# Second attention: heads searched in pairs, two of four score tiles by lists of 16 masked on ScalarE and GpSimd

### What does this kernel compute?

```python
B, N, DIM = (4, 256, 256)          # 16 images in all
H, DH, ORDER = (16, 64, 3)
TOPK = int(0.25 * N)               # 64
scores = jnp.einsum('bhid,bhjd->bhij', q, k) * SCALE
scores = scores + jnp.einsum('bhid,ijd->bhij', q, rel_k)
top_vals = jax.lax.top_k(scores, TOPK)[0]
threshold = top_vals[..., -1:]
scores = jnp.where(scores < threshold, -jnp.inf, scores)
attn = jax.nn.softmax(scores, axis=-1)
v_curr = v
for i in range(ORDER):
    a_v = jnp.einsum('bhij,bhjd->bhid', attn, v_curr)
    if i == 0:
        a_v = a_v + jnp.einsum('bhij,ijd->bhid', attn, rel_v)
    v_curr = a_v
    res = res + alphas[i][None, :, None, None] * v_curr
```

### What does the change do?

The loops over heads become loops over pairs of heads, so VectorE works on four tiles at once. The two tiles of the second head keep the eight rounds. The two tiles of the first head, the chains, take their 64 largest in four bursts of 16: a search, one replacement, a second search. After each of the first three bursts ScalarE compares the tile of exponentials with the exponential of the sixteenth value found (Sign, with a sum of the signs along the row), and GpSimd multiplies exponentials and signs into `left`, in which the taken ones are negative; the next burst searches `left`. Bursts of the two chains alternate. GpSimd turns the sums of signs into marks on the ranks that don't count, and VectorE takes the limit of a chain's row from its lists by one addition with a minimum (`limits`). Selection compares exponentials with that limit in the chain tiles and scores with the threshold in the others. Points and the other work of the second attention are placed anew on all queues, and the writes and reads of the relative band go out once a pair.

```diff
+STRICT = -(1.0 + 2.0 ** -22)
+VOID = 4.0
+TAKEN = -2.0
+HOPS = 3
+CHAINS = ((0, 0), (0, 1))
+BURSTS = [(r % 2, r // 2) for r in range(2 * (HOPS + 1))]
...
-            work = ssb("work", [P, NT, T])
+            work = ssb("work", [P, 2 * NT - len(CHAINS), T])
             top = ssb("top", [P, 2, NT, ROUNDS, 8])
             nmax1 = ssb("nmax1", [P, 2, NT])
+            side = ssb("side", [P, len(CHAINS), T])
+            left = ssb("left", [P, len(CHAINS), T])
+            topE = ssb("topE", [P, len(CHAINS), HOPS + 1, 2, 8])
+            tally = ssb("tally", [P, len(CHAINS), HOPS + 1])
+            rank2 = ssb("rank2", [P, len(CHAINS), HOPS + 1, 16])
+            void = ssb("void", [P, len(CHAINS), HOPS + 1, 16])
+            limit = ssb("limit", [P, len(CHAINS)])
...
+                    def keep_left(h, r):
+
+                        c = BURSTS[r][0]
+                        pool.wait_ge(side_ready, HOPS * len(CHAINS) * (h // 2) + r + 1)
+                        pool.tensor_tensor(left[:, c, :], probs1[:, (h + CHAINS[c][0]) % SLOTS, CHAINS[c][1], :],
+                                           side[:, c, :], ALU.mult).then_inc(left_ready, 1)
+
+                    def void_ranks(h):
+
+                        pool.wait_ge(side_ready, HOPS * len(CHAINS) * (h // 2 + 1))
+                        if h:
+                            pool.wait_ge(limit_ready, len(CHAINS) * (h // 2))
+                        pool.tensor_tensor(
+                            void[:, :, :, :].rearrange("p c k i -> p (c k) i"),
+                            rank2[:, :, :, :].rearrange("p c k i -> p (c k) i"),
+                            tally[:, :, :].rearrange("p c k -> p (c k)").unsqueeze(2)
+                            .to_broadcast([P, len(CHAINS) * (HOPS + 1), 16]), ALU.subtract).then_inc(void_steps, 1)
+                        pool.wait_ge(void_steps, h // 2 + 1)
+                        pool.tensor_scalar(void[:, :, :, :], void[:, :, :, :], 0.5, VOID, ALU.is_ge, ALU.mult)\
+                            .then_inc(void_ready, 1)
...
                         negate(0)
+                        negate(1)
                     for h in range(H1):
                         for p in range(4 * h, 4 * h + 4):
-                            if h % 2 == 0 and p == 4 * h + 1:
+                            q = p % 8
+                            if now is not None:
+                                if 1 <= q <= HOPS * len(CHAINS):
+                                    keep_left(p // 8 * 2, q - 1)
+                                if q == ROUNDS - 1:
+                                    void_ranks(p // 8 * 2)
+                            if q == 2:
                                 for g in n.pairs(h):
                                     low(g)
+                            if p == 4 and now is not None:
+                                if old is not None:
+
+                                    pool.wait_ge(av_ps, 1)
+                                pool.tensor_copy(v1[:, :, :], v1_next).then_inc(v1_moved, 1)
                             if nxt is not None:
                                 for k, at in enumerate((NORM0, NORM1, NORM3)):
                                     if p == at:
@@ -841,24 +900,20 @@
                                     pool.wait_ge(rs0_ready, (k - 1) // 2)
                                     scale0(k - 3)
                                     scale0(k - 2)
-                            if h % 2 and p == 4 * h + 2:
-                                for j in n.makes(h):
-                                    rel_add(2 * j)
-                                    rel_add(2 * j + 1)
+                            for j in n.makes(h):
+                                if q in (6, 7):
+                                    rel_add(2 * j + q - 6)
                             if old is not None and p == ADD1:
                                 pool.wait_ge(stats_end, 1)
                                 pool.tensor_tensor(rstd_e[:, :], vareps_e[:, :], mhalf[:, :], ALU.pow)\
                                     .then_inc(rstd_end_ready, 1)
-                        if now is not None:
-                            scale(h)
-                            if h + 1 < H1:
-                                negate(h + 1)
-                        if h == 0 and now is not None:
-                            if old is not None:
-
-                                pool.wait_ge(av_ps, 1)
-                            pool.tensor_copy(v1[:, :, :], v1_next).then_inc(v1_moved, 1)
                         if h % 2:
+                            if now is not None:
+                                scale(h - 1)
+                                scale(h)
+                                if h + 1 < H1:
+                                    negate(h + 1)
+                                    negate(h + 2)
...
+                    for h in range(0, H1, 2):
+                        p = 4 * h
+                        point(p)
+                        for g in n.pairs(h):
                             probs_over(2 * g)
-                        for g in second:
+                        for j in n.makes(h):
+                            qk1(j)
+                        point(p + 1)
+                        for j in n.makes(h):
+                            rel(j)
+                        for g in n.pairs(h):
+                            probs_over(2 * g + 1)
+                        point(p + 2)
+                        for g in n.pairs(h):
+                            band_over(g)
+                        point(p + 3)
+                        for g in n.pairs(h):
+                            order(g, 0)
+                        point(p + 4)
+                        for j in n.makes(h):
+                            front(j)
+                        for g in n.pairs(h):
                             av_over(g, 0)
-                        point(4 * h)
-                        for j in n.makes(h):
-                            if h % 2 == 0:
-                                qk1(j)
-                        for g in first:
-                            probs_over(2 * g + 1)
-                        for g in second:
+                        point(p + 5)
+                        for g in n.pairs(h):
                             order(g, 1)
-                        point(4 * h + 1)
-                        for j in n.makes(h):
-                            if h % 2:
-                                front(j)
-                        for g in first:
-                            band_over(g)
-                        for g in second:
+                        point(p + 6)
+                        for g in n.pairs(h):
                             av_over(g, 1)
-                        for j in n.makes(h):
-                            if h % 2 == 0:
-                                rel(j)
-                        point(4 * h + 2)
-                        for g in first:
-                            order(g, 0)
-                        for g in second:
+                        point(p + 7)
+                        for g in n.pairs(h):
                             order(g, 2)
-                        point(4 * h + 3)
...
+                    def split(h, r):
+
+                        c, k = BURSTS[r]
+                        x, t = CHAINS[c]
+                        act.wait_ge(list_ready, (HOPS + 1) * len(CHAINS) * (h // 2) + r + 1)
+                        if k == 0:
+                            if h:
+                                act.wait_ge(p1_ready, h)
+                            act.activation(topE[:, c, 0, :, :], top[:, x, t, 0:2, :], ACT.Exp,
+                                           bias=nmax1[:, x, t:t + 1]).then_inc(list0_ready, 1)
+                            act.wait_ge(list0_ready, len(CHAINS) * (h // 2) + c + 1)
+                        act.activation(side[:, c, :], probs1[:, (h + x) % SLOTS, t, :], ACT.Sign, scale=STRICT,
+                                       bias=topE[:, c, k, 1, 7:8], accum_out=tally[:, c, k + 1:k + 2])\
+                            .then_inc(side_ready, 1)
...
+                    for h in range(0, H1, 2):
+                        p = 4 * h
                         if now is not None:
                             exp1(h)
-                        point(4 * h)
+                        split_next(h, 0)
+                        point(p)
+                        for g in n.pairs(h):
+                            probs_leave(2 * g)
                         for j in n.makes(h):
-                            if h % 2 == 0:
-                                qk_out(j)
-                        for g in first:
+                            qk_out(j)
+                        if now is not None:
+                            exp1(h + 1)
+                        point(p + 1)
+                        split_next(h, 1)
+                        for j in n.makes(h):
+                            rel_leave(2 * j)
+                        for g in n.pairs(h):
                             probs_leave(2 * g + 1)
```

(229 more changed lines are left out.)

10 lines of the change are left out of this document (3 added, 7 removed).

### What did one profiled run look like?

The page is one execution under the profiler, slowest core; times in us unless marked ns, Lnnn a source line. Parts: engine busy times, 40 slices in busy tenths (PEclk is TensorE's granted clock), DMA queues, the critical chain, the costliest instruction groups (busy, mean ns, idle before and its releaser), DMA issues. The chain is left out here.

```text
span 4105.1 us, 65598 instructions
## 1 busy us (share of the span) xinstructions
PE 2939.5 (72%) x17976; PEld 1947.6 (47%) x17976; DVE 3611.2 (88%) x14848; ACT 1878.2 (46%) x5687; POOL 1407.1 (34%) x2517
## 2 busy tenths in 40 slices
PE   0477777877777777777777777777777777765455
PEld 0344554555555545545555555555554555543222
DVE  7539999999999999999999999999999999999212
ACT  0235454555545454545455554545454555543100
POOL 0114343343434343434334343434333434433001
PEclk9878888898888888888889888888888888887676
DMA  6012222222222222222222222222222222222499
GB/s 199 26 38 80 84 74 83 82 81 80 86 74 84 88 77 83 82 82 76 83 82 78 84 86 74 82 90 71 89 79 85 74 85 72 88 84 87 139 379 315
DMA packets 362022, 396.17 MB, mean 97 GB/s; under 512 B 88851, under 2 KB 350518, under 8 KB 359734
## 3 DMA queue, kind: packets, MB, share of 16 engines
q1 hardware_dynamic: 357046, 387.78, 29.3%
q10 hardware_dynamic: 4608, 4.20, 0.3%
HBM read 202.62 MB, written 189.27 MB: 95 GB/s over the span
## 5 line engine op out<-in xcount | busy, mean ns | idle before, releaser
L1513 DVE MAX8 top<-work 128x8 f32<-128x256 f32 x3584 | 1329.7, 412 | 0.6
L1521 DVE MATCH_REPLACE8 work<-top,work 128x256 f32<-128x256 f32 x3072 | 1232.4, 408 | 0.0
L790 POOL TENSOR_TENSOR scores<-scores,rel_in 128x512 f32<-128x512 f32 x256 | 322.8, 1282 | 536.2 <-ACT scores L1186 461.0
L802 POOL TENSOR_SCALAR probs<-probs,rsum 128x256 f32<-128x256 f32 x512 | 238.0, 477 | 781.3 <-DVE rsum L1539 781.3
L1306 ACT ACTIVATE probs<-scores,nmax 128x256 f32<-128x256 f32 x512 | 231.8, 501 | 413.1 <-POOL nmax L770 412.9
L795 POOL TENSOR_SCALAR probs<-probs,rsum 128x128 f32<-128x128 f32 (+1 forms) x512 | 220.4, 448 | 481.8 <-DVE rsum L1448 481.7
L1186 ACT ACTIVATE probsT<-bank 128x384 f32<-128x384 f32 (+1 forms) x512 | 276.8, 545 | 203.5 <-PE bank L908 118.6
L1116 PE MATMUL bank<-probsT,av 128*64 128x256 f32 x2048 | 297.7, 414 | 89.8 <-ACT av L1186 86.7
L1071 PE MATMUL bank<-xnT,wqk 128*128 128x256 f32 x1024 | 322.9, 471 | 51.0 <-ACT xnT L1186 51.0
L1083 PE MATMUL bank<-ident,probs 128*128 128x128 f32 x1024 | 182.9, 308 | 152.6 <-SPq L731 98.6
L1195 ACT ACTIVATE probs<-probs,nmax 128x128 f32<-128x128 f32 (+1 forms) x512 | 229.0, 455 | 132.8 <-DVE nmax L1440 132.7
(11 more groups left out here) (205 smaller groups left out, 6605.8 us busy)
## 6 DMA issues: line engine op xcount, KB each, us to landing
rel_scr<-rel_sb SPq DMA_DIRECT2D x256, 383.0 KB, 2.5
rel_in<-rel_scr SPq DMA_DIRECT2D x256, 256.0 KB, 3.2
att_scr<-probs SPq DMA_DIRECT2D x256, 256.0 KB, 2.2
w_all<-in_w SPq DMA_DIRECT2D x32, 1024.0 KB, 14.3
w<-in_w SPq DMA_DIRECT2D x32, 1024.0 KB, 12.6
band<-att_scr SPq DMA_DIRECT2D x256, 127.0 KB, 2.3
img<-in_x SPq DMA_DIRECT2D x4, 1024.0 KB, 5.3
h_tok<-img SPq DMA_DIRECT2D x4, 1024.0 KB, 3.9
```

The source lines that it names most:

```text
L790: pool.tensor_tensor(s, s, flat(rel_in[:, f % 2]), ALU.add).then_inc(s1_ready, 1)
L802: ins = pool.tensor_scalar(probs1[:, h % SLOTS, t, :], probs1[:, h % SLOTS, t, :], rsum1[:, h % 2, t:t + 1], 1.0, ALU.mult, ALU.mult)
L1513: last[t] = ch.step(dve.max(top[:, h % 2, t, r, :], src))
L1521: last[t] = ch.step(dve.match_replace(work[:, t, :], top[:, h % 2, t, r, :], src, NEG))
```

### What were the times without the change?

| what | value |
| --- | --- |
| median of 3 runs | 4102.81 us (4102.66 to 4104.94) |
| the profiled execution | 4106.82 us, span 4105.1 us |
| VectorE (DVE) busy | 3611.2 us, 88% |
| TensorE matmul (PE) busy | 2939.5 us, 72%; its weight loads 1947.6 us |
| ScalarE (ACT) busy | 1878.2 us, 46% |
| GpSimd (POOL) busy | 1407.1 us, 34% |
| VectorE searches in later rounds, MAX8 | 3584 of 412 ns, 1329.7 us busy |
| VectorE replacements in later rounds | 3072 of 408 ns, 1232.4 us busy |

### What was expected?

The prediction took VectorE as the bound, busy 971 us of 1000 in the turns. From 4103 us it subtracted 215 us of VectorE work and added 90 us of stalls: about 3980 us, range 3850 to 4110.

### What happened to the run time?

The kernel now needs 19.4% more time.

The changed kernel takes 4902.12 us (median of 4 runs, 4898.62 to 4904.63) against 4103.88 us: 1.194 times as long, 95% interval 1.192 to 1.196. That is 798 us slower. The prediction was 3980 us, with a range of 3850 to 4110.

The account below looks back on a forecast made before the run.

Parts of the forecast that it names:

- VectorE's saving: On VectorE's queue in the turns: 280 us of replacements go, 64 us of short reductions come, leaving 215 us.
- The 768 replacements left out: On VectorE: each chain tile keeps 4 replacements of 7, so 6 go, 2.2 us a pair, 280 us over 128 pairs.
- The reductions for the limits: Added on VectorE: two short reductions a pair over 64 values, 0.25 us each, 64 us in all.
- the price of the waits: VectorE's stalls between bursts of a chain, from queues that run in order: 0.7 us a pair, 90 us.
- The hand-over itself: Between bursts of a chain: compare 0.50 plus 0.20 us, GpSimd product 0.73, together 1.4 us, covered by 2.6 us on VectorE.
- strongest counter-case: ScalarE late after several bursts, above all at first-layer exponentials: stalls 2.3 us a pair, 295 us, about 4180 us; slower: chance 0.17.

### Why was the prediction wrong?

It said: VectorE bounds the turns (the stretch in which the images run as a pipeline), the change takes about 215 us off its queue, waits give 90 us back, so 3980 us. Measured were 4902 us. In the changed kernel two of the four score tiles of a pair of heads take their largest values in lists of 16. Behind a list ScalarE makes a compare (a Sign of the tile with a sum), GpSimd a product that masks the values already taken, and only then can VectorE search that tile again: this is the ring below.

1. **VectorE's saving was about right, in part because misses cancelled.** Its busy time fell by 195 us (3611 to 3416). The 768 replacements left out had been put at 280 us; by their starts in the trace before (0.78 us for two) they are some 300, an estimate. The reductions for the limits took 0.54 us each on average where 0.25 us had been estimated, 128 us in all and not 64. Against that the selections, for which nothing had been forecast, took 241 us where they had taken 270.

2. **The step that failed is the price of the waits; and the new order by pairs, which rearranges the work on every queue, was put at nothing.** 0.7 us a pair of heads was allowed for stalls, 90 us. VectorE's idle time rose by 993 us (494 to 1487). It waited 868 us in 128 pairs for the masked values alone, 6.8 us a pair, and the new order with none of the lists already cost 188 us. The hand-over itself was priced well (compare 0.51 us and 0.20 us, product 0.73 us); what was missing is the time that a compare stands in ScalarE's queue, 3.9 to 4.6 us on average for three of the six of a pair. The prediction saw that more stood in that queue than fits, named late compares as its strongest counter-case, and gave their stalls (2.3 us a pair) a third of their size.

3. **The main cause is that the new order by pairs leaves ScalarE's queue no room for the compares: 768 signs that cost nothing in the old order cost 245 us in the new one. VectorE's wait in the ring is where most of the loss shows.** Two pairs of runs tell. 768 spare signs, each a Sign of a constant tile of the compare's size with a sum that nobody waits for, cost the old order nothing (4104.1 us, ratio 1.000, 0.999 to 1.001), and as many such signs cost the new order by pairs, with all tiles in eight rounds, 245 us (4292 to 4537 us). The new order alone, without any lists, already took 4292 us, 188 us more than before: between 1000 and 3000 us TensorE there waits 377 us for ScalarE where it had waited 204, ScalarE 867 us for TensorE where it had been 583, and VectorE 70 us for TensorE at the points where it had been nothing.

4. **So the loss adds up in this order:**

| kernel | us | step |
| --- | --- | --- |
| before | 4104 | |
| pairs, eight rounds on all tiles | 4292 | +188 |
| pairs with lists and products, no compares | 4320 | +28 |
| the same with compares that no product waits for | 4615 | +295 |
| the change | 4902 | +287 |

The runs of the third and fourth rows leave out the masking: their products take ones. The 4615 us is one run; the same kernel with GpSimd's clip of the previous pair's probabilities one point later took 4642 us. The second step holds the saving: VectorE's busy time fell by 287 us there (3636 to 3348) and the kernel took 28 us longer all the same, with VectorE waiting 297 us for products. The third step is work in ScalarE's queue: 295 us / 768 = 0.38 us for each compare of 0.71 us. The fourth is the price of the products' waiting for them, and here the ring costs by itself. No run put lists into the old order by heads, so it is not shown that the ring would cost less there. Steps taken in another order would share the loss otherwise.

5. **Why moving one instruction did not help.** With the compares one place further ahead on ScalarE, they came 1.6 to 1.7 us after their lists and not 3.9 to 4.6, for the three that had been latest, yet the kernel took 4942 us: ScalarE now waited 443 us for lists where it had waited 197, the evictions behind came later, and GpSimd's clip, which needs one of them, waited 264 us of 2000 where it had waited 44. With VectorE freed from the products until the end of the pair the kernel took 4774 us, and VectorE waited 531 us for the limits there, while GpSimd still waited for the compares as long as before. Both move the wait and leave ScalarE's queue as long as it was.

6. **On reading occupancy.** Before the change VectorE was busy 971 us of 1000 in the turns and the prediction took it for the bound. The Trainium skill (Perfetto Trace Analysis, Identifying the Most-Contended Engine) says to optimise the engine with the highest occupancy first, and counts occupancy as a fair measure, for Vector, Scalar and GpSimd, of how close they are to roofline. The kernel before fits that: work added to ScalarE there cost nothing. The new order does not: with all tiles in eight rounds VectorE was busy 1844 us of 2000 and ScalarE 1000, and still more work on ScalarE cost time.

Open is which of the moved places makes ScalarE and TensorE wait for each other (the order of evictions, of matmuls, or the band's transfers once a pair); no run separated them. Nor did the spare signs stand at the same places in both orders: three follow the first three points of each head in the old one, in the new one they stand at the places of the six compares.

### What carries over to other kernels?

When work is moved from the bound engine to one that is half idle, price its place in that engine's queue and not only its length: what stands ahead of it, and what that waits for. Busy shares do not show whether a queue has room; a spare instruction of the same cost that nobody waits for does, in one run, and it should be tried in the new order and not in the old one. And when a change restages the queues and moves work at once, time the restaging alone first.

### What did the runs show of the hardware?

TensorE's granted clock was lower in the changed kernel, but its busy time alone does not tell the clock. Between 1000 and 2000 us it was granted 0.80 of the upper of its two levels (2.4 GHz; the lower is 1.2) where it had been 0.86, busy 684 us where it had been 768. The same matmul of 128x256 for queries and keys took 513 ns on average (1000 to 3000 us) where it had taken 471. Without any compares, lists and products kept, the clock was 0.87 at 732 us busy:

```profile
1000.00:2000.00 1000.00, 732.06 (x4454) 493.00 (x4452) 838.56 (x3532) 512.09 (x1570) 545.53 (x923) 0.87 0.24 75
```

That kernel took 216 us more than the one before, at a clock no lower than before: a lower clock is not what makes the first two steps together. With compares that no product waits for it was 0.85 (busy 682 us). How much of the last two steps a lower clock makes, no run separated.

An instruction of VectorE was held up beside one of GpSimd's. The two reductions of one pair's limits, and what GpSimd did at that time:

```profile
2016.15 1.25 DVE L1630 CUSTOM_DVE_ANT_0 void<-topE,void 128x64 f32<-128x64 f32 x1 [2.43 <-POOL void L814]
...
2017.34 0.21 DVE L1630 CUSTOM_DVE_ANT_0 void<-topE,void 128x64 f32<-128x64 f32 x1
```

```profile
2016.06 1.26 POOL L834 TENSOR_TENSOR scores<-scores,rel_in 128x512 f32<-128x512 f32 x1
```

The first took 1.25 us and ended 0.08 us after GpSimd's addition, the second 0.21 us. In the next pair, with GpSimd idle at their start, the two took 0.20 and 0.22 us. Of all 256 reductions 78 took over 1 us; each of them began during one of GpSimd's additions of this line (L834) and ended 0.08 to 0.09 us after it. The 130 with GpSimd idle took 0.19 to 0.23 us, and so did 15 that began during GpSimd's power of only 128x2 elements. The 768 first searches of a burst on the masked values took 0.38 to 0.43 us and the replacements there 0.40 to 0.42 us, whatever GpSimd did. The Trainium skill (SBUF — State Buffer, Who interferes with whom) has this rule: a VectorE instruction with two inputs in SBUF contends with a GpSimd instruction that reads SBUF, one with a single input, outside the modes that use two ports, does not. The trace agrees in both halves beside the addition (the reduction has two inputs, a search one); beside the short power no delay showed.
